# Four transformer layers on eight cores: the end of a head pair in six pieces, two small roots on GpSimd, and another order of matmuls in a key tile

### Which function is being tuned?

```python
x = x + attn_a(layernorm(x))   # causal, 16 heads of 64
x = x + ffn(layernorm(x))      # attention without mask, weights with low-rank experts added
x = x + attn_b(layernorm(x))   # retention scan, gate, no softmax
x = x + ffn(layernorm(x))

def attn(q, k, v):             # in attn_a and in both ffn
    s = softmax(q @ k.T * head_size ** -0.5)
    return (s @ v) @ Wo.T
```

### Which lines change?

- The sums are laid out by head and then stretch. At the pair's end VectorE still copies the two value tiles (each now signals for itself), and transposes the sums in blocks of 32 out of PSUM, after which one column of each block holds a value per row. Piece 0 inverts these 128 x 16 values, piece 1 copies them to the partitions of their head, pieces 2 and 3 transpose them back, broadcast, to 128 x 512, and pieces 4 and 5 multiply. The pieces are placed one at a time behind the groups of the following key tiles.
- The guard and rstd are computed on GpSimd with the operation pow.
- In a key tile the plan places scores and exponentials of both tiles, then other groups with the whole share of the key tile (before: half before and half after the values), then the values; a group isn't cut so that one matmul is left. GpSimd's mask comes after these groups.
- The next pair's first values wait for the copy of their own tile; the first sums wait for the transposition.

```diff
+    def piece(self, n=1, upto=None):
+        while self.ends and n > 0 and (upto is None or self.ends[0][0] in upto):
+            g, i = self.ends.pop(0)
+            if i == NEND - 1:
+                self.count("cx", ("cx", g.L, g.h, g.p))
+            self.step("gp", g, i)
+            n -= 1
...
-                a1 = it.n if must else min(it.n, ai + max(1, int(credit / it.w + 0.999)))
+                a1 = it.n if must else min(it.n, ai + max(1, int(credit / it.w + 0.5)))
+                if it.n - a1 == 1:
+                    a1 = it.n
...
             if c.last:
+                P.piece(99)
                 P.step("ge", c.g, c)
-                P.count("cx", ("cx", L, h, c.g.p))
-                P.step("gn", c.g)
+                P.ends += [(c.g, i) for i in range(NEND)]
...
-            half = credit / 2
-            credit = half
+            for i in range(len(c.tiles)):
+                P.step("S", c, i)
+                P.step("E", c, i)
             fill(k, False)
+            P.piece()
+            if any(m for _, _, m, _ in c.tiles):
...
+                P.step("mk", c)
             if k > 0:
                 close(cyc[k - 1])
-            credit += half
-            fill(k, False)
+            if credit > 1.5:
+                fill(k, False)
+            P.piece()
...
                     for (cl, s, msk, ti) in c.tiles:
+                        if c.tk == 0:
+                            t.wait_ge(vGE, 3 * (g.gi - 1) - 2 + cl)
...
-                                q0 = 64 * cl + 32 * hd
+                                q0 = 64 * hd + 32 * cl
...
+                    v_.tensor_copy(PVF[0], PVB[0]).then_inc(vGE, 1)
+                    v_.tensor_copy(PVF[1], PVB[1]).then_inc(vGE, 1)
                     v.wait_ge(sDN, c.dn)
-                    v_.tensor_copy(PVF[0], PVB[0])
-                    v_.tensor_copy(PVF[1], PVB[1])
-                    v_.tensor_copy(DN, DENB).then_inc(vGE, 1)
-                elif st[0] == "gn":
-                    g = st[1]
-                    v.wait_ge(vGE, g.gi)
-                    chain(v_.reciprocal(DN, DN))
-                    join()
-                    for cl in range(2):
+                    v_.transpose(DT, DENB).then_inc(vGE, 1)
+                elif st[0] == "gp":
+                    g, i = st[1:]
+                    if i == 0:
+                        v.wait_ge(vGE, 3 * g.gi)
+                        chain(v_.reciprocal(RR[:], DT.rearrange("p (b j) -> p b j", j=32)[:, :, 0]))
+                    elif i == 1:
+                        join()
                         for q in range(4):
-                            q0 = 64 * cl + 32 * (q // 2)
-                            ins = v_.tensor_copy(RB[cl][32 * q:32 * q + 32, :], DN[q0:q0 + 32, :])
-                    chain(ins)
...
+                            for cl in range(2):
+                                f = 32 * (2 * (q // 2) + cl)
+                                ins = v_.tensor_copy(R16[32 * q:32 * q + 32, 16 * cl:16 * cl + 16],
+                                                     RR[f:f + 32, :])
+                        chain(ins)
+                    elif i in (2, 3):
+                        join()
+                        cl = i - 2
+                        chain(v_.transpose(
+                            RB[cl].rearrange("p (b j) -> p b j", j=32),
+                            R16[:, 16 * cl:16 * cl + 16].unsqueeze(2).broadcast_to([128, 16, 32])))
+                    else:
+                        cl = i - 4
...
                         ins = v_.tensor_mul(ctx(g.L, g.p, g.h * 1024 + cl * CH, CH), PVF[cl], RB[cl])
-                    ins.then_inc(vCX, 1)
+                        if i == 5:
+                            ins.then_inc(vCX, 1)
...
-                    s_.activation(NEGC[:, col:col + 1], KMX[:, 16 + col:17 + col], AF.Ln).then_inc(aSF, 1)
...
-                    s_.activation(RSD[tt % 2][:, 0:1], MV[tt % 2][:, 1:2], AF.Ln,
...
+                elif st[0] == "neg":
...
+                    g.wait_ge(vFE, at[("v", "NQ", L, h, p)])
...
+                    g_.tensor_tensor(GSC[:, 0:1], KMX[:, 16 + col:17 + col], PWC[:, 0:1],
+                                     ALU.pow).then_inc(gSF, 1)
...
+                    g_.tensor_scalar(NEGC[:, col:col + 1], GSC[:, 0:1], -sc, None,
+                                     ALU.mult).then_inc(gNG, 1)
+                elif st[0] == "rs":
...
+                    g.wait_ge(vLN, at[("ln1", L, tt)])
+                    g_.tensor_scalar(RSD[tt % 2][:, 0:1], MV[tt % 2][:, 1:2], EPS, None,
+                                     ALU.add).then_inc(gSF, 1)
...
+                    g_.tensor_tensor(RSD[tt % 2][:, 1:2], RSD[tt % 2][:, 0:1], PWC[:, 1:2],
+                                     ALU.pow).then_inc(gRS, 1)
```

More of the change, by code:

```diff
@@ L22 @@
 NRING = 6
+NEND = 6
 FFN = ("f1", "f2")
@@ L70, in __init__ @@
         self.norms = []
+        self.ends = []
     def step(self, *a):
@@ L119, in atoms @@
                 self.flush(key=("ln", grp.L, grp.args[0]))
+            if grp.kind == "O":
+                self.piece(99, [g for g, _ in self.ends if (g.L, g.h) == (grp.L, grp.args[0] // 8)])
             self.begin(grp)
@@ L341, in attention @@
             credit = min(credit, 0.0) + rate
-            half = credit / 2
-            credit = half
+            for i in range(len(c.tiles)):
+                P.step("S", c, i)
+                P.step("E", c, i)
             fill(k, False)
+            P.piece()
+            if any(m for _, _, m, _ in c.tiles):
+                for (_, _, m, ti) in c.tiles:
+                    if m:
+                        P.count("mk", ("mk", ti))
+                P.step("mk", c)
             if k > 0:
                 close(cyc[k - 1])
-            credit += half
-            fill(k, False)
+            if credit > 1.5:
+                fill(k, False)
+            P.piece()
             while qi < len(queue) and queue[qi][1] <= k:
@@ L592, in build_program @@
     MV = [sb(f"MV{i}", [128, 2], F32) for i in range(2)]
+    PWC = sb("PWC", [128, 2], F32)
+    GSC = sb("GSC", [128, 2], F32)
+    RR = sb("RR", [128, 16], F32)
+    R16 = sb("R16", [128, 32], F32)
     RSD = [sb(f"RSD{i}", [128, 2], F32) for i in range(2)]
@@ L611, in build_program @@
     SQ = misc(2048)
-    DN = misc(1024).bitcast(F32)
+    DT = misc(1024).bitcast(F32)
     PVF = [misc(1024).bitcast(F32) for _ in range(2)]
@@ L658, in build_program @@
     sSC, sPV, sDN, sFL = sem("t_score"), sem("t_pv"), sem("t_den"), sem("t_grp")
-    aEX, aNG, aRS, aGE, aYQ, aGT, aBS = (sem("s_exp"), sem("s_neg"), sem("s_rstd"), sem("s_grp"),
-                                         sem("s_ysq"), sem("s_gate"), sem("s_bst"))
+    aEX, aGE, aYQ, aGT, aBS = sem("s_exp"), sem("s_grp"), sem("s_ysq"), sem("s_gate"), sem("s_bst")
+    gNG, gRS, gSF = sem("g_neg"), sem("g_rstd"), sem("g_self")
     vFE, vGE, vCX, vLN, vXN, vPR, vGT, vBS, vBA, vSF = (
@@ L864, in _ @@
                 elif st[0] == "S":
-                    c = st[1]
+                    c, i = st[1:]
                     g = c.g
@@ L871, in _ @@
                     q = QT[g.gi % 2]
[L872 to L879, removed]
+                    cl, s, _, ti = c.tiles[i]
+                    if ti > 2:
+                        t.wait_ge(aEX, ti - 2)
+                    pd = PSD[(ti - 1) % 2]
+                    mm(pd[:, s:CH], ks[0:64, :], q[0:64, cl * CH + s:(cl + 1) * CH],
+                       start=True, stop=True, tile_position=(0, 0))
+                    mm(pd[:, CH + s:2 * CH], ks[64:128, :], q[64:128, cl * CH + s:(cl + 1) * CH],
+                       start=True, stop=True, tile_position=(64, 0)).then_inc(sSC, 1)
                 elif st[0] == "PV":
@@ L883, in _ @@
                     if c.tk == 0:
-                        t.wait_ge(vGE, g.gi - 1)
                         t.wait_ge(vFE, max(at[("v", "V", g.L, m, j)]
@@ L901, in _ @@
                         g = c.g
+                        if c.tk == 0:
+                            t.wait_ge(vGE, 3 * (g.gi - 1))
                         for (cl, s, _, ti) in c.tiles:
@@ L917, in _ @@
                     t.wait_ge(aGE, st[3])
-                    t.wait_ge(vGE, st[4])
+                    t.wait_ge(vGE, 3 * st[4])
                     for i in range(2):
@@ L939, in _ @@
                 if st[0] == "E":
-                    c = st[1]
+                    c, i = st[1:]
                     g = c.g
-                    s.wait_ge(aNG, at[("neg", g.L, g.h, g.p)])
+                    s.wait_ge(gNG, at[("neg", g.L, g.h, g.p)])
                     sc = ASCALE if g.L == "a" else 1.0
                     col = (g.gi - 1) % 16
[L945 to L960, removed]
-                    s_.activation(NEGC[:, col:col + 1], KMX[:, 16 + col:17 + col], AF.Ln).then_inc(aSF, 1)
[L962 to L971, removed]
-                    s_.activation(RSD[tt % 2][:, 0:1], MV[tt % 2][:, 1:2], AF.Ln,
[L973 to L977, removed]
@@ new lines, in _ @@
```

(68 more changed lines are left out.)

### What does the profiler show before the change?

How to read it: one execution, slowest core, us unless ns; L and a number is a source line. 1 busy time by engine, 2 the same in 40 slices (tenths; PEclk the granted TensorE clock), 3 DMA queues, 4 the chain that set the end, 5 groups by cost and what they waited for, 6 DMA issues and landing times.

```text
span 3336.3 us, 39243 instructions; the slowest of 8 cores (3320.5 to 3336.3 us)
## 1 busy us (share of the span) xinstructions
PE 2322.1 (70%) x13448; PEld 725.8 (22%) x13448; DVE 1314.8 (39%) x1994; ACT 1512.1 (45%) x1726; POOL 396.6 (12%) x423
## 2 busy tenths in 40 slices
PE   3655677767587767767766679775877676766676
PEld 1211211112232111111111234332311111111112
DVE  3344433235643242333323447666423323233232
ACT  0232246654105656666765322110066565766752
POOL 0232122211001101100001210000011010000022
PEclk9887888989888988888889889887988897899988
DMA  4100030002510000001101461114100000101013
GB/s 103 38 13 13 26 63 13 14 7 76 167 62 28 13 21 19 13 16 39 57 1 45 90 150 39 44 45 157 48 26 20 20 13 20 29 23 54 1 57 127
DMA packets 48528, 151.08 MB, mean 45 GB/s; under 512 B 6608, under 2 KB 6736, under 8 KB 48080
## 3 DMA queue, kind: packets, MB, share of 16 engines
q1 hardware_dynamic: 36000, 125.49, 11.0%
q0 software_dynamic: 12336, 23.07, 4.6%
HBM read 138.06 MB, written 33.55 MB: 51 GB/s over the span
## 4 chain that ended last, share of the span: by engine, by line
PE 46%; DVE 26%; issue 12%; ACT 9%; DMA 4%; POOL 2%; DVEq 1%; ACTq 0%; SPq 0%; POOLq 0%
ACT MISC L953 8%; PE psx L894 6%; PE psd L876 6%; PE psx L807 6%; DVE MISC L1146 5%; DVE MISC L1141 5%; PE psx L811 4%; PE psx L907 4%; PE psx L829 3%; PE psd L802 3%; PE psx L837 3%; PE psx L802 3%; PE psd L837 2%; DVE STT L1164 2%; PE psx L815 2%
## 5 line engine op out<-in xcount | busy, mean ns | idle before, releaser
L953 ACT ACTIVATE MISC<-psd,NEGC 128x1024 bf16<-128x1024 f32 (+3 forms) x1344 | 1375.0, 1083 | 875.7 <-PE psd L878 874.0
L876 PE MATMUL psd<-MISC,KT 64*128 64x512 bf16 (+3 forms) x1344 | 464.6, 396 | 120.2 <-ACT MISC L953 114.4
L894 PE MATMUL psx<-MISC,VT 128*64 128x512 bf16 (+3 forms) x1344 | 446.7, 412 | 38.5 <-POOL MISC L1305 20.5
L878 PE MATMUL psd<-MISC,KT 64*128 64x512 bf16 (+3 forms) x1344 | 470.0, 400 | 0.0
L896 PE MATMUL psx<-MISC,VT 128*64 128x512 bf16 (+3 forms) x1344 | 448.3, 413 | 0.0
L807 PE MATMUL psx<-XB,MISC 128*128 128x512 bf16 x480 | 157.8, 413 | 138.9 <-DVE MISC L1092 122.9
L811 PE MATMUL psx<-XB,MISC 128*128 128x512 bf16 x480 | 167.1, 415 | 95.8 <-DVE MISC L1061 76.5
L1299 POOL TENSOR_TENSOR MISC<-MISC 128x512 bf16<-128x512 bf16 x96 | 99.7, 1038 | 1083.0 <-DVE MISC L1061 864.9
L907 PE MATMUL psx<-MISC,ONESs 128*32 128x512 bf16 (+3 forms) x2688 | 225.6, 399 | 0.0
L1299 POOL TENSOR_TENSOR MISC<-KT 128x512 bf16<-128x512 bf16 x96 | 99.6, 1038 | 1009.6 <-DVE KT L1054 846.8
L876 PEld LDWEIGHTS psd<-MISC,KT 64*128 64x128 bf16 x1344 | 102.5, 94 | 459.2 <-issue 450.8
(11 more groups left out here) (176 smaller groups left out, 2710.7 us busy)
## 6 DMA issues: line engine op xcount, KB each, us to landing
Xs<-XA SPq DMA_DIRECT2D x32, 512.0 KB, 2.9
MISC<-fWq SPq DMA_DIRECT2D x32, 512.0 KB, 3.5
XB<-Xs SPq DMA_DIRECT2D x32, 512.0 KB, 4.0
XB<-xin SPq DMA_DIRECT2D x16, 512.0 KB, 3.4
XA<-xin SPq DMA_DIRECT2D x16, 512.0 KB, 4.0
MISC<-fWk SPq DMA_DIRECT2D x16, 512.0 KB, 3.4
MISC<-fWo SPq DMA_DIRECT2D x16, 512.0 KB, 3.4
Xs<-XB SPq DMA_DIRECT2D x16, 512.0 KB, 2.9
```

The source lines that it names most:

```text
L876: mm(pd[:, s:CH], ks[0:64, :], q[0:64, cl * CH + s:(cl + 1) * CH], start=True, stop=True, tile_position=(0, 0))
L878: mm(pd[:, CH + s:2 * CH], ks[64:128, :], q[64:128, cl * CH + s:(cl + 1) * CH], start=True, stop=True, tile_position=(64, 0)).then_inc(sSC, 1)
L894: mm(PVB[cl][0:64, s:CH], va[:, 0:64], r[:, s:CH], start=(c.tk == 0), stop=lastk, tile_position=(0, 0))
L953: s_.activation(r, pd, AF.Exp, bias=NEGC[:, col:col + 1], scale=sc).then_inc(aEX, 1)
```

### How fast was the old version?

| | |
|---|---|
| time, median of 3 runs | 3354.38 us (3338.26 to 3525.51) |
| profiled execution, its own span (slowest core) | 3336.3 us |
| cores, shortest to longest span | 3320.5 to 3336.3 us |
| TensorE matmul busy | 2322.1 us (70%) |
| ScalarE busy | 1512.1 us (45%) |
| VectorE busy | 1314.8 us (39%) |
| GpSimd busy | 396.6 us (12%) |
| mean granted TensorE clock, share of full | 0.879 |

### Faster or slower?

Run time went down by 15.4%.

| | before | after |
|---|---|---|
| median | 3354.38 us (3338.26 to 3525.51) | 2840.16 us (2839.55 to 2934.50) |
| profiled execution, slowest core | 3336.3 us | 2838.5 us |
| matmul busy, 13448 matmuls each | 2322.1 us | 2201.9 us |
| VectorE busy | 1314.8 us | 1149.1 us |
| mean granted clock of that core | 0.879 | 0.931 |

The change makes the kernel faster: ratio 0.8463, 95% interval 0.8403 to 0.8522, 514 us by the medians. Some executions are slowed on one of the chip's two dies; the ratios and the profiles are of executions without that.

What follows compares the result with a forecast made beforehand. The prediction took VectorE's unbroken block at each head pair's end to bound the seam between pairs. Its sum, 3354 - 340 - 45 + 25 + 15 - 30, gave about 2980 us, range 2880 to 3100.

Steps and rivals of the forecast that it cites:

- the block bounds the seam between pairs: Attention, VectorE: an unbroken 10.1 us at each head pair's end delays the shared PSUM bank's eviction; TensorE stood 9.74 us.
- The seam's price: End of each of 48 head pairs: TensorE's wait falls from 9.7 to about 2.5 us, 340 us in all.
- delayed evictions: After each pair's end: the new pieces delay other evictions by 0.5 us per pair, costing 25 us.
- The prices of the new operations: VectorE, pair's end: reciprocal 0.2 us, eight small copies 1.6 at most, two transpositions 1.4, two products 1.3; 4.5 in all.
- The slow matmuls: TensorE after the seam's stall: about 1 us of slow matmuls per pair goes away, 45 us.
- The roots: Guard and norms' root leave ScalarE, perhaps 30 us gained; GpSimd's root costs 30 us, partly hidden, entered as 15.
- the feared slow case: GpSimd: power takes several microseconds, guard and norms queue behind its loads' additions, 670 us lost, 3640 us; slower 0.03.
- exponentials that pass while statistics are awaited: ScalarE, with guard and root gone: exponentials no longer held up while statistics are awaited, perhaps 30 us gained.
- 360, 0 and 15: Forecast gains in us: pair's end 340 + 45 - 25, order of groups unpriced, roots 30 less 15.
- the range of 2880 to 3100: Whole kernel: the predicted span in us around the expected 2980; faster was given 0.94.

### Why was the prediction right in kind and too small?

**Main cause.** VectorE's unbroken block at the end of a head pair held up the eviction of the one PSUM bank that other groups share. With the pair's end alone changed, the kernel took 2943.4 us in the profiled execution and 392 us less by the ratio, 76% of the 514 us. This step, "the block bounds the seam between pairs", was right.

**The seam's price.** The forecast said that TensorE's wait at the seam, the place where one head pair ends and the next begins, falls by 7 us per pair, 340 us in all, and that delayed evictions take 25 back. Over 40 of the 48 pair passes TensorE's waits for VectorE fell from 423 to 138 us with the pair's end alone changed, 7.1 us per pass, and that figure has the delayed evictions in it. So the 340 were right in the mean, and the 25 did not come on top. Single stretches differ: in six equal passes of an ffn the wait fell from 61.4 to 8.5 us, 10.2 to 1.4 each. The prices of the new operations held: a reciprocal of 16 values 0.25 us (0.2 said), small copies 0.21 (0.2), transpositions 0.71 (0.7).

**What of it is the cut.** With the same short work left in one stretch the kernel took 3041.07 us, 201 more than with pieces; with the old long work in pieces it took 2946.72, 107 more. Both are needed, and leaving out the cut costs more.

**The slow matmuls.** The forecast gave 1 us of slow matmuls per pair, 45 in all, to the stall. With the pair's end alone TensorE's busy time fell by 56 us (2322.1 to 2266.3), so the net figure held, but in part by luck. In the six passes TensorE was busy 252.4 us before, 246.2 with the pair's end alone, 235.4 with the roots on GpSimd too, and 229.1 with all three parts, at granted clocks of 0.87, 0.94, 0.99 and 0.99. With the stall gone there still were stretches at the lower of the two levels (1.2 and 2.4 GHz), ahead of the seam: 35 of the 285 us of the six passes (counted in steps of 1 us, a granted clock under 0.9). The kernel before had one too, at least 6.5 us at a granted clock of 0.50 before the stall that the forecast read. With the roots on GpSimd 4 us of it were left, under the old order as under the new. Why is open: the waits just ahead of such a stretch (1.09 and 0.74 us) stand in the changed kernel's trace as well, where the clock stayed at 1.00. The Trainium skill, "TensorE: Matmul & The Clock Gate", section "Part 1: The HAM clock gate", says that the array falls to the lower clock after idling and returns only once it has been busy for a while. The trace of the one-stretch kernel agrees: four matmuls took 1.86 us after an idle of 6.38 us, and 1.04 us 3.3 us later. A stretch ahead of the seam, with no wait over 1.09 us just before it, is not explained by such an idle.

**The step that failed** is one that the forecast left out: it set the new order of groups in a key tile at nothing. With the old order put back the kernel took 2913.85 us, 73.7 more. Before, a key tile's share of groups was split in two halves; one group could end and the next begin with only the scores between, about 0.6 us, while the bank was still being evicted. With the halves alone put back the kernel took 2885.49 us, 45.3 more, and TensorE's waits for VectorE over 40 of the 48 passes rose from 97 to 145 us. These waits stood in the trace before (12 of 0.5 us in the six passes), small beside the seam's.

**The roots** were a term of the right sign and too small: 30 us were granted for ScalarE and 15 taken for GpSimd. With the roots put back on ScalarE the kernel took 2866 us, 26 more, from two executions. GpSimd's power took 0.58 to 0.60 us, so the feared slow case (several microseconds, 3640 us) was never near. That the gain comes from exponentials that pass while statistics are awaited, as the forecast had it, isn't shown; the granted clock above rose with this part.

**The sum.** One part after another, by profiled executions: 3345 before (the median there), 2943 with the pair's end, 2866 with the order too (the kernel with the roots put back), 2840 with all three. That is 401, 77 and 26 us where the forecast had 360, 0 and 15; the order is the largest of the three gaps, and with the old order the time, 2913.85 us, lies inside the range of 2880 to 3100.

### What carries over to other kernels?

On an engine that works in order, look for the longest run of instructions ahead of an eviction that another engine awaits, not for its share of busy time: VectorE was 39% busy here, and the block at the pair's end cost some 390 us. Cut such work into pieces between evictions (201 us here) and shorten the pieces (107 us), for example by inverting one value per row in place of a broadcast one. And where groups share one PSUM bank, put as much other work as there is between the end of one and the begin of the next; many waits of half a microsecond added up to some 50 us here.

### What did the runs show of the hardware?

VectorE's products of two SBUF tiles take longer beside a GpSimd product. In the changed kernel a GpSimd product overlaps the last two pieces of a pair's end (1107.08 us in the timeline above), and two products that took 1.29 us before take 1.68:
```profile
1106.57 1.04 POOL L1316 TENSOR_TENSOR MISC<-KT 128x512 bf16<-128x512 bf16 x1 [9.72 <-DVE KT L1054]
```
The mean of these products rose from 688 to 792 ns; in the kernel with all pieces in one stretch, where they run before GpSimd's turn, it is 688 again. The Trainium skill, "SBUF — State Buffer", section "SBUF: two separate sides", says that a VectorE operation with two SBUF inputs and a GpSimd operation that reads SBUF lock each other out of a shared pair of ports. The trace agrees with a delay (products between 639 and 1076 ns).

In six pair passes of the first ffn the changed kernel's TensorE ran at a mean granted clock of 0.99 on each of the eight cores, busy 85% of the stretch on the slowest.
